# Heads in strips of 64 partitions for both attentions of a merged stage, and a new split of expert weights between its engines

## The edit

Each head gets a strip of 64 partitions, two heads to 128. Its strip of a query is [qh, qh, ql, -max], its strip of the keys [kh, kl, kh, 1], 49 rows that are used. So one array of queries and one of keys replace two of each, a head's maxima are one product over 48 rows and its transposed scores one product over 49 rows: a group of four heads and 125 keys takes four products of 112 columns where it took two of 448. A group is four heads of the same parity, and one turning (four transposes of 112x128) serves eight heads, so that it is needed half as often. The list of events is reordered for that. Of the experts' weights 18 pieces (six experts) are split in "at" where 12 were: three of the six new low halves come after the second batch entry's halves (shalf 1), three in the tail, after its first row norm (shn 0); all by GpSimd. The six low halves that are left in "ex1" go to VectorE, GpSimd's list there ends with the softmax's power, and the search for the best experts works on a copy (l3), so that it no longer waits for that power. One of nine repeated mask products is dropped.

```diff
-M_LOADS = {"ex0": (0, M_STAGED), "at": (M_STAGED, 5), "ex1": (5, E1)}
-M_PIECES = {"at": range(0, 3 * 4), "ex1": range(3 * 4, 3 * E1)}
+M_LOADS = {"ex0": (0, M_STAGED), "at": (M_STAGED, 6), "ex1": (6, E1)}
+M_PIECES = {"at": range(0, 3 * 6), "ex1": range(3 * 6, 3 * E1)}
+M_LOW_BY = ["pool" if j in M_PIECES["at"] else "dve" for j in range(3 * E1)]
...
-DIAGONAL = 128 + PAD
+STRIP = 128 // 2
+TERMS = 3 * HD1
...
-    core.q1, core.q2 = (keep(n, [S, B, H1 // HG, HG * DIAGONAL], F16) for n in ("q1", "q2"))
+    core.q = keep("q", [S, B, H1 // 2, 2 * STRIP], F16)
...
-        first, second = slice(i * PAD, i * PAD + HD1), slice(i * PAD + HD1, (i + 1) * PAD)
-        for odd in range(2):
-            of = slice((HG * odd + i) * HD1, (HG * odd + i + 1) * HD1)
-            for to, at, half in ((self.core.k1, first, self.khi), (self.core.k1, second, self.klo), (self.core.k2, first, self.khi)):
-                sp.dma_start(to[at, :, odd:H1 // HG:2, :], half[of, :, :, :]).then_inc(self.core.k_moved, 16)
+        for h in (2 * i, 2 * i + 1):
+            of, pairs = slice(h * HD1, (h + 1) * HD1), slice(h // 2, H1 // 2, H1 // 2 // DC)
+            for n, half in enumerate((self.khi, self.klo, self.khi)):
+                first = h % 2 * STRIP + n * HD1
+                sp.dma_start(self.core.k[first:first + HD1, :, pairs, :], half[of, :, :, :]).then_inc(self.core.k_moved, 16)
...
+def wait_low(core, eng, n):
+    for by in ("pool", "dve"):
+        after(eng, core.m_low[by], M_LOW_BY[:n].count(by))
...
+    order = [("cx", 0, 0), ("cx", 1, 0), ("cq", 0, 0), ("cq1T", 0, 0)]
+    order += [e for i in range(HG) for e in of(0, "cmax", HG, i)] + of(1, "cmax", HG, 0) + of(1, "cmax", HG, 1) + [("cq1T", 0, 1)]
+    order += of(1, "cmax", HG, 2) + of(1, "cmax", HG, 3) + of(2, "cmax", HG, 0) + [("cq2T", 0, 0)] + of(2, "cmax", HG, 1)
     for g in range(len(groups) + 1):
-        order += of(g, "cst", CT, 0) + of(g + 2, "cmax", HG, 0) + of(g + 1, "cq2T")
-        order += fill.get((g, 0), []) + of(g, "cst", CT, 1) + of(g + 2, "cmax", HG, 1)
-        order += fill.get((g, 1), []) + of(g, "cst", CT, 2)
-        order += of(g - 1, "cpv", HG, 0) + of(g + 2, "cmax", HG, 2) + of(g - 1, "cpv", HG, 1)
-        order += fill.get((g, 2), []) + of(g + 2, "cmax", HG, 3) + of(g - 1, "cpv", HG, 2)
-        order += of(g + 3, "cq1T") + of(g - 1, "cpv", HG, 3) + fill.get((g, 3), [])
-    def first(c, what):
-        return [(what, 0, c)] if 0 <= c < H1 // HG else []
-    def second(c, what):
-        return [(what, 1, c)] if 0 <= c < H1 // HG else []
-    fill = {0: [("sxr", 1, 0)], 1: [("sx", 1, 0)], 2: [("sqk", 1, 0)]}
-    for c in range(H1 // HG):
-        order += first(c, "sst") + first(c + 2, "smax") + first(c + 1, "sq2T") + first(c - 1, "spv") + first(c + 3, "sq1T")
-        order += fill.get(c, [])
-    order += [("sturn", 1, 0), ("spv", 0, 3), ("shalf", 1, 0), ("sout", 0, 0), ("sq1T", 1, 0), ("skT", 1, 0), ("shT", 0, 0),
-              ("smax", 1, 0), ("skT", 1, 1), ("sq1T", 1, 1), ("sv", 1, 0), ("smax", 1, 1), ("sq2T", 1, 0), ("sq1T", 1, 2)]
-    fill = {0: [("swo", 0, 0), ("swo", 0, 1)], 2: [("shn", 0, 0)], 3: [("srouter", 0, 0)],
-            4: [("sout", 1, 0), ("shT", 1, 0), ("swo", 1, 0), ("swo", 1, 1), ("shn", 1, 0), ("srouter", 1, 0)]}
-    for c in range(H1 // HG + 1):
-        order += second(c, "sst") + second(c + 2, "smax") + second(c + 1, "sq2T") + second(c - 1, "spv") + second(c + 3, "sq1T")
-        order += fill.get(c, [])
+        odd = g % 2
+        order += of(g, "cst", CT, 0) + (of(2, "cmax", HG, 2) if g == 0 else []) + of(g + 3, "cmax", HG, 0) * (g > 0)
+        order += fill.get((g, 0), []) + of(g, "cst", CT, 1) + (of(2, "cmax", HG, 3) if g == 0 else []) + of(g + 3, "cmax", HG, 1) * (g > 0)
+        order += turned((g + 1) // 2, "cq2T") * odd + fill.get((g, 1), []) + of(g, "cst", CT, 2)
+        order += (of(3, "cmax", HG, 0) + of(3, "cmax", HG, 1)) * (g == 0)
+        order += of(g - 1, "cpv", HG, 0) + of(g + 3, "cmax", HG, 2) + of(g - 1, "cpv", HG, 1) + fill.get((g, 2), [])
+        order += of(g + 3, "cmax", HG, 3) + of(g - 1, "cpv", HG, 2) + turned(g // 2 + 2, "cq1T") * (1 - odd)
+        order += of(g - 1, "cpv", HG, 3) + fill.get((g, 3), [])
+    order += [("sst", 0, 0), ("sxr", 1, 0), ("smax", 0, 3), ("sst", 0, 1), ("sx", 1, 0), ("sq2T", 0, 1), ("spv", 0, 0), ("sst", 0, 2),
+              ("sqk", 1, 0), ("spv", 0, 1), ("sst", 0, 3), ("sturn", 1, 0), ("spv", 0, 2), ("spv", 0, 3), ("shalf", 1, 0),
+              ("sout", 0, 0), ("sq1T", 1, 0), ("skT", 1, 0), ("shT", 0, 0), ("smax", 1, 0), ("smax", 1, 1), ("skT", 1, 1),
+              ("sq1T", 1, 1), ("sv", 1, 0), ("sq2T", 1, 0), ("smax", 1, 2), ("sst", 1, 0), ("smax", 1, 3), ("sst", 1, 1),
+              ("swo", 0, 0), ("swo", 0, 1), ("sq2T", 1, 1), ("spv", 1, 0), ("sst", 1, 2), ("spv", 1, 1), ("sst", 1, 3),
+              ("shn", 0, 0), ("spv", 1, 2), ("spv", 1, 3), ("srouter", 0, 0), ("sout", 1, 0), ("shT", 1, 0), ("swo", 1, 0),
+              ("swo", 1, 1), ("shn", 1, 0), ("srouter", 1, 0)]
...
 M_HIGHS_AFTER = {("cx", 1, 0): 5, ("cst", 0, 2): 1, ("cst", 0, 5): 1, ("cst", 0, 8): 1, ("cst", 0, 11): 1, ("cst", 1, 2): 1,
-                 ("cst", 1, 5): 1, ("cst", 1, 8): 1}
+                 ("cst", 1, 5): 1, ("cst", 1, 8): 1, ("cst", 1, 11): 1, ("sst", 0, 1): 1, ("sst", 0, 3): 1, ("sst", 1, 0): 1, ("sst", 1, 1): 1, ("sst", 1, 2): 1}
 M_LOWS_AFTER = {("cq1T", 0, 0): 4, ("cst", 0, 2): 2, ("cst", 0, 5): 1, ("cst", 0, 8): 1, ("cst", 0, 11): 1, ("cst", 1, 2): 1,
-                ("sxr", 0, 0): 1, ("shalf", 0, 0): 1}
-STEADY_AFTER = {("spv", 1, 3): 3, ("shT", 1, 0): 2, ("swo", 1, 1): 9, ("shn", 1, 0): 3, ("srouter", 1, 0): 6}
+                ("sxr", 0, 0): 1, ("shalf", 0, 0): 1, ("shalf", 1, 0): 3, ("shn", 0, 0): 3}
+STEADY_AFTER = {("spv", 1, 3): 3, ("shT", 1, 0): 2, ("swo", 1, 1): 8, ("shn", 1, 0): 3, ("srouter", 1, 0): 6}
...
+        def flat(a, b):
+            return a[:, b].rearrange("p c w -> p (c w)") if a is q else a[:, b, :]
+        def places(a, b):
+            return flat(a, b).rearrange("p (h w) -> p h w", w=STRIP)
+        def first_two(a, b):
+            return places(a, b)[:, :, 0:2 * HD1].rearrange("p h (two d) -> p h two d", two=2)
+        def third(a, b):
+            return places(a, b)[:, :, 2 * HD1:TERMS]
+        def of_head(h, rows):
+            return slice(h % 2 * STRIP, h % 2 * STRIP + rows)
+        def query(qT, n, h, rows):
+            return qT[of_head(h, rows), n % 2, h // 2 % NC * S:(h // 2 % NC + 1) * S]
+        def head(c, i):
+            return H1 // 2 * (c // 2) + 2 * i + c % 2
...
-                    if what == "shalf" and b == 0:
-                        pool.wait_ge(sq2_ready, 1)
+                    if what == "shalf":
+                        pool.wait_ge(sq2_ready, at("shalf", b))
...
-                            pe.wait_ge(m_ready, at("cmax", b, j * HG + HG - 1))
-                        for i in range(HG):
-                            last = pe.transpose(bank[:].bitcast(F16)[:, i * S:(i + 1) * S],
-                                                own_block((q1, q2)[what == "cq2T"], b, j, i), idh)
+                            pe.wait_ge(m_ready, at("cmax", b, 2 * HG * (j + 1) - 1))
+                        for i in range(NC):
+                            last = pe.transpose(bank[:].bitcast(F16)[:, i * S:(i + 1) * S], q[:, b, NC * j + i, :], idh)
                         last.then_inc((q1T_written, q2T_written)[what == "cq2T"], 1)
                     if what == "cmax":
-                        c, i = j // HG, j % HG
-                        pe.wait_ge(q1T_ready, at("cq1T", b, c))
-                        pe.matmul(bank[0:S, 0:C], q1T[:, at("cq1T", b, c) % 4, i * S:(i + 1) * S], k1[:, b, c, :],
+                        n, h = at("cq1T", b, j // HG // 2), head(j // HG, j % HG)
+                        pe.wait_ge(q1T_ready, n)
+                        pe.matmul(bank[0:S, 0:C], query(q1T, n, h, TERMS), k[of_head(h, TERMS), b, h // 2, :],
                                   start=True, stop=True).then_inc(max_written, 1)
                     if what == "cst":
                         c, t = j // CT, j % CT
-                        keys = slice(t * CP, (t + 1) * CP)
-                        pe.wait_ge(q2T_ready, at("cq2T", b, c))
-                        pe.matmul(bank[0:CP, 0:W], k1[:, b, c, keys], q1T[:, at("cq1T", b, c) % 4, :], start=True, stop=False)
-                        pe.matmul(bank[0:CP, 0:W], k2[:, b, c, keys], q2T[:, at("cq2T", b, c) % 4, :], start=False, stop=True)\
-                          .then_inc(st_written, 1)
+                        n = at("cq2T", b, c // 2)
+                        pe.wait_ge(q2T_ready, n)
+                        for i in range(HG):
+                            h = head(c, i)
+                            last = pe.matmul(bank[0:CP, i * S:(i + 1) * S], k[of_head(h, TERMS + 1), b, h // 2, t * CP:(t + 1) * CP],
```

(71 more changed lines are left out.)

106 lines of the change are left out of this document (48 added, 58 removed).

## The program it belongs to

```python
def _L1_xattn_ref(query, key, value, Wq, bq, Wk, bk, Wv, bv, Wo, bo):
    q = (query @ Wq + bq)  # 16 heads of 16
    k, v = (key @ Wk + bk), (value @ Wv + bv)
    attn = softmax(einsum('bhqd,bhkd->bhqk', q, k) * 16 ** (-0.5), axis=-1)
    return einsum('bhqk,bhkd->bqhd', attn, v).reshape(B, Nq, 256) @ Wo + bo

def _L1_ffn_ref(x, ...):
    # causal self attention with rotary embedding, 16 heads of 16
    h = x + attention(rmsnorm(x, attn_norm_w), wq, wk, wv, wo, freqs_cis)
    return h + moe_ffn(rmsnorm(h, ffn_norm_w), router_w, w1, w2, w3)

def moe_ffn(x, router_w, w1, w2, w3):   # 8 experts, best 2 of the softmax
    h1, h3 = einsum('th,ehi->eti', xt, w1), einsum('th,ehi->eti', xt, w3)
    ye = einsum('eti,eih->eth', silu(h1) * h3, w2)
    return einsum('te,eth->th', combine, ye)

x = x + tanh(g_xattn[1]) * _L1_xattn_ref(_layernorm(x), ctx, ctx, ...)
x = x + tanh(g_ffn[1]) * _L1_ffn_ref(_layernorm(x), ...)
```

## The kernel as it stood

| | |
|---|---|
| time before, median of 3 runs | 400.71 us (397.52 to 400.9) |
| time of the profiled execution | 397.8 us |
| its span, slowest core (core 0) | 395.9 us |
| spans of the 8 cores | 385.5 to 395.9 us |
| mean granted TensorE clock, core 0 | 0.873 |
| TensorE busy | 345.3 us (87%) |
| VectorE busy | 221.2 us (56%) |
| ScalarE busy | 186.8 us (47%) |
| GpSimd busy | 147.3 us (37%) |

### One profiled run, no edit

How to read it: one execution, slowest core, us unless ns; L and a number is a source line. 1 busy time by engine, 2 the same in 40 slices (tenths; PEclk the granted TensorE clock), 3 DMA queues, 4 the chain that set the end, 5 groups by cost and what they waited for, 6 DMA issues and landing times. The chain is left out here.

```text
span 395.9 us, 7545 instructions; the slowest of 8 cores (385.5 to 395.9 us)
## 1 busy us (share of the span) xinstructions
PE 345.3 (87%) x2850; PEld 282.2 (71%) x2850; DVE 221.2 (56%) x486; ACT 186.8 (47%) x426; POOL 147.3 (37%) x84
## 2 busy tenths in 40 slices
PE   0989876893999999999996489999989986999996
PEld 0544654652898889888884258887768576999996
DVE  3487765537734656436423376754545366677743
ACT  2476652222574656657451735553535143454430
POOL 2000141100767768776730277422000056444400
PEclk9999998565799999999999569988978896888887
DMA  5598500960159999999990345400000054150000
GB/s 140 153 325 281 194 2 20 258 207 1 37 192 269 272 290 336 308 306 303 297 277 9 109 148 172 141 20 2 2 0 2 0 161 128 33 161 2 1 2 23
DMA packets 37035, 55.24 MB, mean 140 GB/s; under 512 B 2666, under 2 KB 27656, under 8 KB 36872
## 3 DMA queue, kind: packets, MB, share of 16 engines
q1 hardware_dynamic: 36472, 54.53, 46.0%
q10 hardware_dynamic: 528, 0.24, 0.3%
HBM read 53.38 MB, written 0.23 MB: 135 GB/s over the span
## 5 line engine op out<-in xcount | busy, mean ns | idle before, releaser
L776 POOL TENSOR_TENSOR w_first<-w_staged,w_first 128x1024 f16<-128x1024 f32 x32 | 69.7, 2200 | 54.9 <-ACT w_first L767 54.9
L1354 POOL TENSOR_TENSOR m_split<-w_staged,m_split 128x1024 f16<-128x1024 f32 x24 | 51.1, 2136 | 45.5 <-ACT m_split L1347 29.6
L1284 PE MATMUL ex_yb<-w_second,ex_h 128*128 128x256 f32 x256 | 59.2, 384 | 0.2 <-DVE ex_yf L1175 0.2
L1284 PEld LDWEIGHTS ex_yb<-w_second,ex_h 128*128 128x128 f32 x256 | 47.4, 190 | 6.2 <-issue 0.5
L1272 PE MATMUL ex_hid<-ex_xT,w_first 128*128 128x128 f16 x768 | 47.8, 225 | 0.9 <-ACT ex_xT L1216 0.8
L1272 PEld LDWEIGHTS ex_hid<-ex_xT,w_first 128*128 128x128 f16 x768 | 45.2, 101 | 3.6 <-issue 3.4
L1229 ACT ACTIVATE ex_h<-ex_hid,b 128x128 f32<-128x128 f32 x128 | 36.5, 368 | 18.0 <-PE ex_hid L1272 18.0
L1180 DVE SCALAR_TENSOR_TENSOR ex_y<-ex_yf,ex_slot_gate,ex_y 128x256 f16<-128x256 f32 x16 | 28.9, 1807 | 9.3 <-ACT ex_y L1243 9.3
L2089 PE MATMUL ex_z<-hT,m_split 128*128 128x224 f16 x192 | 27.6, 289 | 3.7 <-DVE ex_p L2011 3.6
L1175 DVE TENSOR_TENSOR ex_yf<-ex_yb,b 128x256 f32<-128x256 f32 x16 | 6.8, 425 | 40.5 <-PE ex_yb L1284 40.5
L2089 PE MATMUL ex_u<-hT,m_split 128*128 128x224 f16 x192 | 27.1, 285 | 1.2 <-PEq L107 1.2
(11 more groups left out here) (334 smaller groups left out, 621.0 us busy)
## 6 DMA issues: line engine op xcount, KB each, us to landing
w_staged<-in_w SPq DMA_DIRECT2D x16, 1024.0 KB, 15.2
w_second<-in_w SPq DMA_DIRECT2D x16, 1024.0 KB, 13.3
w_staged<-in_m_w SPq DMA_DIRECT2D x24, 512.0 KB, 5.8
b<-in_b SPq DMA_DIRECT2D x1, 2048.0 KB, 12.4
xa_wl<-in_w0l SPq DMA_DIRECT2D x1, 768.0 KB, 12.9
k<-khi SPq DMA_DIRECT2D x16, 46.9 KB, 7.0
ctx<-in_ctx SPq DMA_DIRECT2D x2, 281.2 KB
rows<-in_rows SPq DMA_DIRECT2D x1, 544.5 KB, 17.5
```

Source lines behind the costliest of these rows:

```text
L776: eng.tensor_tensor(core.w_first[:, e % RING, 1, at], core.w_staged[:, e % STAGES, at], core.w_first[:, e % RING, 0, at], ALU.subtract).th ...
L1284: last = pe.matmul(yb[0:SLOTS, 0:D], h[:, e % 2, f, :], core.w_second[:, e % RING, f * D:(f + 1) * D], start=(f == 0), stop=(f == FC - 1))
L1354: eng.tensor_tensor(core.m_split[e][:, 1, n, :], core.m_staged[:, e % M_STAGED, n, :], core.m_split[e][:, 0, n, :], ALU.subtract).then_inc ...
```

## Forecast, written ahead of the run

The prediction took TensorE to bound the merged stage. From 400.7 us it took off 7 for lighter TensorE work and 5.6 in the last stage, and added 1 for blocked VectorE operations: 389 us, range 381 to 396.5.

## Measured

The edit cost 10.5% of the run time.

The changed kernel takes 441.14 us (median of 4 runs, 440.46 to 441.52) against 399.71 us before (4 runs): ratio 1.1051, 95% interval 1.0972 to 1.113. It is 41 us slower.

What follows compares the result with a forecast made beforehand.

Steps and rivals of the forecast that it cites:

- the 0.81 of the old stage: Merged stage: TensorE's granted clock stays at 0.81, so 8.9 us saved at full clock become 11, of which 7 reach the end.
- The way to a slower kernel that it named: Before the last stage: blocked VectorE operations starve TensorE, clock 0.5 for 18 us, 406 us; slower by over 1% had chance 0.05.
- The saving of 8.9 us at full clock: Merged stage, TensorE: narrower transposed scores save 4.3 us in cross attention and 1.4 in self attention, 64 fewer turns 3.2.
- 1 us for GpSimd's new pieces beside VectorE: Self attention and tail: GpSimd's added pieces block VectorE operations on which the maxima and last norm hang, 1 us net lost.
- TensorE was the engine to look at in the merged stage: Merged stage, first half: TensorE is the limit, busy 43.1 of 49 us, against 31.1 for VectorE, the next.
- TensorE's waits of 3.6 us for VectorE and the low clock behind them: Last (expert) stage: the 3.6 us of waits go, and the clock's recovery from 0.69 gives 2 us more, 5.6 together.

## Review

### Why the prediction was wrong

The prediction was 389 us, 11 us faster; the kernel became 41 us slower.

**The main cause.** TensorE was granted 1.2 GHz through nearly all of the merged stage: 0.56 on average where it had been 0.84 (core 4), and the stage grew from 98.8 to 142.2 us. The change gave TensorE narrower products for the transposed scores (112 columns in place of 448), and these and the products of the row maxima on a part of the partitions (48 or 49 rows in place of 128), and with that mix the clock didn't hold. Three measurements bear on it. With 20 wide mask products put in front, the clock rose to 1.00 and was back at 0.50 within 6 us of their end, with TensorE busy 3.00 of 3.00 us before it fell. With all 128 partitions in use and the narrow products kept, the stage took 120 to 127 us at 0.61 to 0.67. With the products 448 columns wide again as well, it took 111 to 121 us at 0.70 to 0.78, although TensorE had 14,336 columns more to stream. The work itself had not grown: busy time times clock, an estimate of it at full clock, went from 74 us (88.31 x 0.84) to 70 (125.63 x 0.56). Why the clock is not quite back with wide products on 128 partitions stays open. The Trainium skill ("TensorE: Matmul & The Clock Gate", section "What's actually happening") says that the clock follows "how busy the PE has been recently"; the trace agrees only if busy is not the profile's busy time, for it shows 19.73 busy of 20 us at 0.50.

**The step that failed: the clock was carried over as a constant.** The prediction took the 0.81 of the old stage and divided its saving by it. It should have asked what the new mix does to the clock, since the saving consisted in giving TensorE less to stream. The way to a slower kernel that it named had the clock falling through starvation, waits behind blocked VectorE operations, and came to 406 us; the clock stayed at 1.2 GHz without any starvation, with TensorE busy 58.5 of the 60 us from 240 to 300 us.

**A term that was left out: the way between whole-array and half-array products.** The saving of 8.9 us at full clock rested on four 112-column products taking 0.20 us, as they do among products on all partitions. As work it was sized well: with 65 rows the estimate by busy time and clock is 66 us against 74 before. But on 48 or 49 rows only 4 of these 8 us are left. At full clock in the self attention four such products took 0.34 us and the unchanged mask product behind them 0.32, in place of 0.20 and 0.19: 0.27 us for the way there and back, and 0.38 at 1.2 GHz. The order of events has 40 such excursions. When the products were given 65 rows, where 64 had changed nothing, the stage fell by 14 us at the median of the cores, from 142.2 to 128.3. The Trainium skill ("TensorEngine Tiling (Array Packing)", section "Tiling Modes") has a rule that bears on this: "Changing tiling mode (not just tile) drains the TensorE", with row tiles of 64 rows among its modes. The trace agrees if a product on at most 64 rows counts as another mode: the step in time lies between 64 and 65 rows.

**The tail was under-sized.** The prediction allowed 1 us for GpSimd's new pieces beside VectorE. With the tail's three taken out, the stretch from the last attention scores to the expert stage became 3.4 to 5.7 us shorter. One operation on VectorE, 0.35 us by itself, had taken 6.36 us beside the three pieces of 6.29; since it stands between two attention steps, TensorE waited 2.90 to 5.32 us for it. The kernel before had shown the pattern, a 16-column operation of 1.90 us beside such a piece. The Trainium skill ("SBUF — State Buffer", section "SBUF: two separate sides") calls the port that the two share "an exclusive lock, not a bandwidth split"; the trace agrees, and here VectorE's operation did not get through between three pieces issued in a row.

**What held.** TensorE was the engine to look at in the merged stage. In the expert stage TensorE's waits of 3.6 us for VectorE and the low clock behind them were expected to give 5.6 us: on cores 2 and 3, at full clock in both kernels, it went from 67.8 to 61.9 us, 5.9 us less, and TensorE's waits for VectorE from 4.3 to 0.5 us.

**The sum.** At the median of the eight cores the stage grew from 98.2 to 144.7 us. Going to 65 rows took 14 us off (142.2 to 128.3), going to 128 rows 7 more, and the wide products 7 more, to 114.1; on single cores the last two steps gave 1 to 8.5 and 0 to 16 us. The three pieces in the tail were still in that version, and cost some 5.5 of its 114.1 us, by the length of the same stretch. That leaves some 10 us, an estimate, over the 98.2 of the kernel before, which were not isolated: the halved turns, the new order of events and the other added pieces are what is left.

### What to carry to other kernels

A saving on a busy TensorE is counted in columns and rows, and the lighter mix may be granted a lower clock, as here: price the new mix at both levels, and look at the granted clock before the busy time when the result comes. Take the duration of an instruction from neighbours of the same kind: here a product on half of the partitions among products on all of them cost 0.38 us for the way there and back at 1.2 GHz. And put no long GpSimd series beside a VectorE operation on which the next step hangs, even where both engines have slack.

### What was not expected of the hardware

- The clock stayed at 1.2 GHz from 240 to 300 us in the changed kernel while TensorE was busy 58.5 of the 60 us.
- One row decides: with 64 rows from partition 0 or 64 the merged stage took 142 us, with 65 rows 128 us.
- Products on different halves seem to overlap. In the changed kernel, at 1.2 GHz, one product of maxima (375 columns) and four narrow ones of the other half took 0.46 us from one product of maxima to the next (268.31 to 268.77); with 128 partitions the same five took 0.72 us (264.75 to 265.47). The change used this only where the two kinds happened to alternate.
